# Shared tiles that load transposed rows, and an attention pipeline one step shorter

## The diff under test

- Shared tiles: ScalarE evicts the transposed rows of the second block in the layout that the products use, and stores them from its own DMA queue to `xt2`; the shared tiles load them from there into `xr`, and `x_high` and `x_rest` read `xr` instead of a bank that TensorE filled. GpSimd no longer stores `xn2`.
- Attention: products of the probabilities belong to tile s-1 instead of s-2 and gates to tile s-3, in 17 steps; scores come in halves around the transposes; the row sums of the exponentials are taken by VectorE instead of ScalarE's accumulator; K and V go to other banks, so that V's products do not wait for K's evictions.
- Second gates: the choices of the first half are counted ahead of shared tile 3; the transposes of the last 16 row tiles come with shared tiles 4 to 7 instead of 3 to 6; count, top two and places of the second half come one tile later; the VectorE work is cut up and reordered around the tiles; the end-row loads come after shared step 10 of the loading queue.

The core of the diff: first the loading queue and TensorE, then TensorE's shared tiles and ScalarE, then VectorE and GpSimd.

```diff
-            def x_load(g, par, src):
-                if known(g, 2):
-                    sp.wait_ge(xT_ps, g - 1)
+            def x_load(g, par, src, turns=None):
+                if turns is not None:
+                    sp.wait_ge(xT_ps, turns)
+                elif known(g, 2):
+                    sp.wait_ge(x_low, g - 1)
                 sp.dma_start(xr[par][:], src).then_inc(x_rows[par], 16)
...
             def shared_x(t, par):
-                x_load(G1 + t, par, rows(xn2, t))
+                sp.wait_ge(xt2_out[par], 16 * (t // 2 + 2))
+                x_load(G1 + t, par, xt2[t].rearrange("p (u d) -> p u d", u=2))
...
-            for b in range(HB, B):
-                sp.wait_ge(x2_kept[b], 16)
-            run_steps(sp, shared_step, 5, 6, GS - 4, GS - 4)
-
-
-            sp.wait_ge(rt_done, 6)
-            for e in range(E):
-                no_rows(sp.value_load(end_row[0:1, e:e + 1], min_val=e * REGION, max_val=e * REGION + T))
...
+            for t in range(5, GS - 4):
+                for b in range(HB, B):
+                    if t + 2 == 4 * b:
+                        sp.wait_ge(x2_kept[b], 16)
+                shared_step(t, t % 2)
+                if t == 10:
+                    sp.wait_ge(rt_done, 6)
+                    for e in range(E):
+                        no_rows(sp.value_load(end_row[0:1, e:e + 1], min_val=e * REGION, max_val=e * REGION + T))
...
             def kv_product(kv):
                 for q in range(NQ):
-                    if kv:
-                        pe.wait_ge(k_ev, q + 1)
+                    if kv and q == 2:
+                        pe.wait_ge(m_ev, 2)
                     for k in range(KC):
-                        last = mm(bank[q][:, 0:B * NCTX], wkv[kv][:, k, q * P:(q + 1) * P], ctxT[:, k, :],
+                        last = mm(bank[KV_BANKS[kv][q]][:, 0:B * NCTX], wkv[kv][:, k, q * P:(q + 1) * P], ctxT[:, k, :],
...
+                if A:
+                    scores(0, 0)
                 if Bs:
                     prob_t(0)
                 if A:
-                    scores(0)
-                if s in (9, 13):
-                    r = (s - 9) // 4
+                    scores(0, 1)
+                if s in (8, 12):
+                    r = (s - 8) // 4
                     count_slots(r + 1, choices(r), counts_in(bank[0], r))
-                if s >= 4:
-                    gate_turn(s - 4)
+                if s >= 3:
+                    gate_turn(s - 3)
+                folds(s, 0)
+                if s == NP_:
+                    x_turn(0, 0)
                 if Bs:
                     attend(0)
-                folds(s, 0)
-                if s == NP_ + 1:
-                    x_turn(0, 0)
+                if A:
+                    scores(1, 0)
                 if Bs:
                     prob_t(1)
                 if A:
-                    scores(1)
+                    scores(1, 1)
+                if s >= 3:
+                    gate(s - 3)
                 folds(s, 1)
-                if s >= 4:
-                    gate(s - 4)
                 if Bs:
                     attend(1)
-            for s in range(NP_ + 2):
+            for s in range(NP_ + 1):
```

```diff
                 g = G1 + t
-                x_turn(g + 1, 1 - par)
+                if not below(t, GS - 1):
+                    x_turn(g + 1, 1 - par)
                 first_product(g, par, None, 0)
                 second_product(g - 1, 1 - par, None, 0)
...
             def late_turn_step(t, par, p):
-                x_turn(G1 + t + 1, 1 - par)
                 first_product(G1 + t, par, None, 0)
...
             shared_step(2, 0)
-            late_turn_step(3, 1, HP)
-            x_turn(G1 + 5, 1)
-            pe.wait_ge(og_ready, HP + 3)
+            pe.wait_ge(og_ready, HP + 1)
             count_half(0)
-            first_product(G1 + 4, 0, None, 0)
+            first_product(G1 + 3, 1, None, 0)
+            second_product(G1 + 2, 0, None, 0)
             pe.wait_ge(rt_taken, 4)
-            turn(HP + 2)
-            second_product(G1 + 3, 1, None, 0, (0,))
-            gate2(HP + 2)
-            turn(HP + 3)
-            second_product(G1 + 3, 1, None, 0, (1,))
-            gate2(HP + 3)
-            late_turn_step(5, 1, HP + 4)
-            late_turn_step(6, 0, HP + 6)
-            x_turn(G1 + 8, 0)
-            first_product(G1 + 7, 1, None, 0)
+            for t in range(4, 8):
+                late_turn_step(t, t % 2, HP + 2 * (t - 4))
+            first_product(G1 + 8, 0, None, 0)
             pe.wait_ge(og_ready, NP_ + 1)
             count_half(1)
-            second_product(G1 + 6, 0, None, 0)
-            run_steps(pe, shared_step, 8, 8, GS, GS)
+            second_product(G1 + 7, 1, None, 0)
...
-            def x_high(g, par):
-                act.wait_ge(xT_ps, g + 1)
+            def x_high(g, par, of=None):
+                if of == "shared" or of_shared(g):
+                    act.wait_ge(x_rows[par], 16 * (g // 2 + 1))
+                    src = xr[par][:].rearrange("p u d -> p (u d)")
+                else:
+                    act.wait_ge(xT_ps, g + 1 - (GS if of else 0))
+                    src = bank[0][:]
                 if known(g, 2):
                     act.wait_ge(h_ps, 4 * (g - 1))
-                A_(x_h[par][:].rearrange("p k r -> p (k r)"), bank[0][:], ACT.Copy).then_inc(xT_ready, 1)
+                A_(x_h[par][:].rearrange("p k r -> p (k r)"), src, ACT.Copy).then_inc(xT_ready, 1)
...
-                        last = A_(head, head, ACT.Exp, bias=smax[par][u][:, h:h + 1], accum_out=ssum[u][:, h:h + 1])
+                        last = A_(head, head, ACT.Exp, bias=smax[par][u][:, h:h + 1])
...
             def half_turned(p, src, par):
                 act.wait_ge(oT_ps, p + 1)
-                A_(xnT[par][:].rearrange("p u k n -> p (u k n)"), src[:], ACT.Copy).then_inc(oT_ready, 1)
+                act.wait_ge(xt2_out[par], 16 * (p // 2 + 1))
+                A_(xnT[par][:].rearrange("p k n -> p (k n)"), src[:], ACT.Copy).then_inc(oT_ready, 1)
+                act.wait_ge(oT_ready, p + 1)
+                act.dma_start(xt2[ds(p, 1)].rearrange("o p (k n) -> p (o k) n", k=KC), xnT[par][:]).then_inc(xt2_out[par], 16)
```

```diff
-                def sums(u):
-                    v.wait_ge(exp_ready, 2 * s - 1 + u)
-                    if s >= 2:
-                        v.wait_ge(prob_ready, 2 * s - 3 + u)
+                def sums(i, u):
+                    v.wait_ge(exp_ready, 2 * i + u + 1)
+                    link(ve.tensor_reduce(ssum[u][:], score[i % 2][u][:, 0:SK].rearrange("p (h n) -> p h n", n=NK), AX.X, ALU.add))
+                    if i:
+                        v.wait_ge(prob_ready, 2 * i - 1 + u)
                     ve.reciprocal(srec[u][:], ssum[u][:]).then_inc(rec_ready, 1)
...
-            v.wait_ge(c_tanh, 1)
-            v.wait_ge(x2_in[HB], 16)
-            link(ve.tensor_tensor(x2[HB % 2], x2[HB % 2], AR[:, HB * TPB:(HB + 1) * TPB, 0:D], ALU.add))
-            x2_stats(HB)
-
+            x2_sums(HB)
+            place_front(0)
+            x_rest(G1 + 4, 0)
+            gelu_rest(G1 + 3, 1)
+            x2_root(HB)
+            shared_out_step(2, 0)
             x2_normed(HB, 0)
             x2_normed(HB, 1)
-            x_rest(G1 + 4, 0)
+            x_rest(G1 + 5, 1)
             x2_normed(HB, 2)
             x2_normed(HB, 3)
-            gelu_rest(G1 + 3, 1)
-            shared_out_step(2, 0)
-
-            x_rest(G1 + 5, 1)
-            place_half(0)
+            gelu_rest(G1 + 4, 0)
+            place_back(0)
             weigh_half(0)
-            gelu_rest(G1 + 4, 0)
             shared_out_step(3, 1)
...
                     p = HP + 4 * (b - HB) + k
                     pool.wait_ge(o_norm, p + 1)
+                    po.dma_start(AR[:, 2 * p:2 * p + 2, 0:D], xn[k][:]).then_inc(xn_out[k], 16)
+                for k in range(4):
                     xp = x2[b % 2][:, 2 * k:2 * k + 2, :]
                     po.tensor_tensor(xp, xp, sb2[:].unsqueeze(1).broadcast_to([P, 2, D]), ALU.add).then_inc(o_bias, 1)
-                    po.dma_start(rows(xn2, p), xn[k][:]).then_inc(xn_out[k], 16)
-                    po.dma_start(AR[:, 2 * p:2 * p + 2, 0:D], xn[k][:]).then_inc(xn_out[k], 16)
```

More of the change, by code:

```diff
@@ L257, in build @@
         xn_out = [sem(f"xn_out{i}") for i in range(4)]
+        xt2_out = [sem(f"xt2_out{i}") for i in range(2)]
         c_tanh = sem("c_tanh")
@@ L350, in folds_before_attend, with of_shared @@
             return 3 + 7 * b
+        def of_shared(g):
+            return isinstance(g, int) and G1 <= g < M2
         def known(s, least):
@@ L431, in _ @@
             sp.dma_start(out[T:T + SPARE, :].rearrange("(h p) d -> p h d", p=P), fill[:, :, 0:D]).then_inc(filled[0], 16)
-            for s in range(NP_ + 3):
+            for s in range(NP_ + 2):
                 copy_step(s, s % 2)
@@ L440, in _ @@
                     w2_load(0, 0, "W2a")
-                if s in (NP_ - 1, NP_):
-                    k = s - NP_ + 1
```

(78 more changed lines are left out.)

241 lines of the change are left out of this document (121 added, 120 removed).

## What the kernel has to compute

```python
def _cross_attn(text, img, mask, ...):          # 8 heads of 64, 77 + 1 keys
    x = _ln(text, ln_gamma)
    ...
    attn = jax.nn.softmax(sim, axis=-1)
    ...
    return _ln(out @ Wo, out_gamma)

activated = jnp.tanh(attended) + text
moe_out = _moe(activated, probs, w_gate, w1, w2)   # top 2 of 8, 256 places per expert and batch
return jnp.tanh(moe_out + activated)

def _L0_ffn_ref(x, ...):
    logits = x_flat @ gate_w.T
    ...                                            # top 2 of 8, no capacity
    h = jax.nn.gelu(jnp.einsum('tef,...'))
    ...
    sh = jax.nn.gelu(x_flat @ sW1 + sb1)           # the shared expert, over all rows
    out = out + sh @ sW2 + sb2

x = x + _L0_xattn_ref(_layernorm(x), ...)
x = x + _L0_ffn_ref(_layernorm(x), ...)
```

## Where the time went without the edit

| | before |
|---|---|
| time, median of 3 runs | 1350.72 us (1350.4 to 1351.12) |
| profiled execution | 1349.6 us |
| its span in the profile | 1348.1 us |
| mean granted TensorE clock | 0.989 |
| TensorE busy | 1290.3 us, 96% |
| VectorE, ScalarE, GpSimd busy | 894.2, 840.1, 583.1 us |
| chain that ended last | PE 76%, ACT 11%, DVE 4% |
| one attention step, by the repeats of the chain from 120 to 150 us | 11.7 us |

### One profiled run, no edit

One profiled execution on the slowest core, in us unless ns is written; L12 is line 12 of the kernel. 1 busy time (PEld: TensorE's weight loads), 2 busy tenths in 40 slices (PEclk: granted clock), 3 DMA queues, 4 the chain that ended last, 5 costly groups with the idle time before them and its releaser, 6 DMA issues.

```text
span 1348.1 us, 29178 instructions
## 1 busy us (share of the span) xinstructions
PE 1290.3 (96%) x10000; PEld 1247.0 (93%) x10000; DVE 894.2 (66%) x1731; ACT 840.1 (62%) x1874; POOL 583.1 (43%) x491
## 2 busy tenths in 40 slices
PE   7899998999999999999978998999999999999996
PEld 5787776899999999999978998999999999999996
DVE  3546786485555577768595542478777778777784
ACT  6777786444344443444544564688888888888883
POOL 3433567246652343553438671023333333333334
PEclk9999999899999999999989999999999999999999
DMA  9323412456665665565644544477778777778774
GB/s 306 107 99 114 143 65 82 151 152 185 183 170 138 186 169 174 145 184 165 171 142 161 182 169 145 149 230 234 221 221 244 242 234 222 220 232 246 234 235 75
DMA packets 126080, 240.24 MB, mean 178 GB/s; under 512 B 18384, under 2 KB 103232, under 8 KB 111680
## 3 DMA queue, kind: packets, MB, share of 16 engines
q1 hardware_dynamic: 92960, 189.56, 41.9%
q0 software_dynamic: 32608, 49.70, 17.6%
q10 hardware_dynamic: 448, 0.17, 0.1%
HBM read 170.03 MB, written 65.16 MB: 174 GB/s over the span
## 4 chain that ended last, share of the span: by engine, by line
PE 76%; ACT 11%; DVE 4%; POOL 3%; DMA 3%; issue 2%; SPq 1%; POOLq 0%; ACTq 0%; DVEq 0%
PE bank L739 66%; ACT area L991 6%; PE bank L703 3%; PE bank L645 3%; POOL xs L1833 1%; ACT area L984 1%; ACT AR L964 1%; ACT xt L971 1%; PE bank L591 1%; PE bank L692 1%; DMA mask<-in_mask 1%; DMA xr<-xs 1%; PE bank L583 0%; PE bank L782 0%; DVE w_l L1337 0%
## 5 line engine op out<-in xcount | busy, mean ns | idle before, releaser
L739 PE MATMUL bank<-x_h,w_h 128*128 128x256 f32 x1392 | 402.8, 289 | 1.9 <-DVE h_l L1561 1.2
L739 PE MATMUL bank<-w_h,h_h 128*128 128x256 f32 x1392 | 396.8, 285 | 0.0
L739 PE MATMUL bank<-x_h,w_l 128*128 128x256 f32 x1392 | 395.4, 284 | 0.0
L739 PE MATMUL bank<-x_l,w_h 128*128 128x256 f32 x1392 | 395.2, 284 | 0.0
L739 PE MATMUL bank<-w_l,h_h 128*128 128x256 f32 x1392 | 395.2, 284 | 0.0
L739 PE MATMUL bank<-w_h,h_l 128*128 128x256 f32 x1392 | 395.2, 284 | 0.0
L1337 DVE TENSOR_TENSOR w_l<-raw,w_h 128x1024 fp32r<-128x1024 f32 x224 | 267.8, 1250 | 18.5 <-ACT w_h L945 18.5
L739 PEld LDWEIGHTS bank<-x_h,w_h 128*128 128x128 f32 x1392 | 268.7, 193 | 2.6 <-DVE x_l L1342 1.0
L739 PEld LDWEIGHTS bank<-w_h,h_h 128*128 128x128 f32 x1392 | 268.7, 193 | 0.0
L739 PEld LDWEIGHTS bank<-x_l,w_h 128*128 128x128 f32 x1392 | 268.6, 193 | 0.0
L739 PEld LDWEIGHTS bank<-w_l,h_h 128*128 128x128 f32 x1392 | 268.5, 193 | 0.0
(11 more groups left out here) (238 smaller groups left out, 1680.8 us busy)
## 6 DMA issues: line engine op xcount, KB each, us to landing
raw<-in_W1b SPq DMA_DIRECT2D x39, 1024.0 KB
raw<-in_W2b SPq DMA_DIRECT2D x39, 1024.0 KB, 5.3
xr<-xs SPq DMA_DIRECT2D x71, 256.0 KB, 4.7
raw<-in_W1a SPq DMA_DIRECT2D x16, 1024.0 KB
raw<-in_W2a SPq DMA_DIRECT2D x16, 1024.0 KB, 5.1
xs<-fill SPq DMA_DIRECT2D x12, 680.0 KB, 6.0
b2b<-in_b SPq DMA_DIRECT2D x39, 128.0 KB, 4.4
X<-in_x SPq DMA_DIRECT2D x4, 1024.0 KB, 11.4
```

Source lines behind the costliest of these rows:

```text
L739: last = mm(dst, lhs(c, p), rhs(c, q), start=(c == 0 and n == 0), stop=(c == chunks - 1 and n == 2))
```

## Expected

The prediction took TensorE as the bound, busy for 1,290.3 of 1,348.1 us. Its gains summed to 36 us, less 4 us for new waits, giving 1,318 us, with a range of 1,304 to 1,334 us.

## Timing with the edit

New time over old: 0.9751, so faster.

The kernel after takes 1317.2 us (median of 4 runs, 1315.5 to 1319.95), the kernel before 1350.92 us in the same comparison; the ratio is 0.9751, with a 95% interval of 0.9729 to 0.9773. The profiled execution took 1315.5 us, with a span of 1314.0 us.

What follows compares the result with a forecast made beforehand.

Steps and rivals of the forecast that it cites:

- new waits: In the shorter attention pipeline and where the second half's scatters start a tile later: may take 4 us back.
- TensorE as the bound: Whole kernel: TensorE is busy for 1,290.3 of 1,348.1 us, so gains must come from its work, waits or low clock.
- Transposes taken away: Shared tiles: rows arrive transposed, so 15 of 16 load turns vanish, each nearer 0.45 us; 7 us gained.
- Second gates a tile later: Shared tiles: turning rows one tile later gives VectorE time to norm them, ending TensorE's 10.3 us wait; 11 us with clock.
- Loads of the shared rows and the place of the end rows: Shared rows no longer wait behind GpSimd's scatters and end-row loads come earlier; 5 us from 6.7 us of waits and slower clock.
- Attention's step: Attention: ScalarE loses accumulator reads, about 3.1 us a step, so TensorE sets the step; 0.5 us in 14 steps, 7 us.
- One step less in the drain: End of attention: one pipeline step fewer, where the clock is 0.67 for 10 us; perhaps 5 us gained.
- the split banks: Attention: K and V in separate banks; 1 us gained.

## Looking back

### Why the prediction was right in its sum and wrong in one mechanism

The main cause of the measured 33.7 us is that TensorE, busy for 96% of the kernel before, lost waits, and with them time at a low clock, that the order of other engines' work had imposed on it. Of the 34.1 us between the two spans, 21.2 are idle time, which fell from 57.8 to 36.6 us; the other 12.9 are busy time, of which 64 transposes that are gone make 5.9 us (their busy time when they are put back) and the rest, by difference, matmuls that no longer run at a low clock. Most of the gain, 22.6 us, came in the 16 shared tiles. With the second gates alone in their old order there, a wait of 10.4 us for normed rows came back and the stage grew by 12.4 us; with the end-row loads alone late in the loading queue a wait of 6.5 us for rows came back and it grew by 8.2 us; with the transposes' time alone put back it grew by 5.5 us. These make 26.1 us, more than 22.6; each is good to 3 us, and they need not add up, since each is measured with the others removed. All of attention's order and the first loads put back cost 11.8 us.

- The forecast was 36 us less 4 us for new waits, 1,318 us; measured 1317.2 us. TensorE as the bound held: routed tiles, which the change hardly touches, took 479.6 us before and after, and nothing gained ahead was waited away.
- Transposes taken away, forecast as 7 us for 15 turns: it was 16 turns, and their time put back cost 4.9 us (5.5 us in the stage, 5.9 us of busy time, which is 0.37 us a turn instead of 0.45). The mechanism held; the term was too large by 1 to 2 us because a turn was.
- Second gates a tile later, forecast as 11 us with the clock: 12.4 us in the stage, 9.3 us in the whole kernel. The mechanism held: VectorE was busy for 9.5 of 10 us while TensorE waited for its normed rows. The later turns and the new order of VectorE's work were only put back together.
- Loads of the shared rows and the place of the end rows, forecast as 5 us: the end rows alone are 8.2 us in the stage, 7.3 us in the whole. The price of the other queue order was not seen at all: with the waits for the kept rows (which GpSimd stores for the last two batches) also early the stage lost 20.8 us. The kernel before has these waits in the same place, and there TensorE waited only 2.2 us for shared rows ahead of the end rows; that it turned the last rows one tile earlier then is the likely reason and was not tried. That ScalarE stores the rows instead of GpSimd was not tried alone either. The Trainium skill, "DMA: Bandwidth & Descriptors", section "Issuing engines are not separate DMA queues", says that issuing from several engines only saves the time of issuing. No run here shows it by itself: 256 KB of these rows land 2.3 or 2.4 us after ScalarE's issue, and 3.2 or 2.7 us after GpSimd's before, but their layout and place changed too.
- Attention's step, forecast as 7 us because ScalarE would be freed of 3.1 us of accumulator reads a step: the step that failed. The steps of the last twelve tiles shrank by 4.9 us (0.41 us each, against 0.5), but with the reads back on ScalarE alone the kernel took 1317.2 us, and with the scores in one piece as well 1317.7 us. The reads were also taken for more than twice their size: they overlap the Exps, and putting all 256 back added 23.0 us to ScalarE's busy time, 1.4 us a step. What shortened the step was, for the larger part, where the work stands: with ScalarE's copies of the turned probabilities behind the normalization of a text tile again (on top of these two) the twelve steps took 3.4 us more. TensorE's product waits for exactly these copies (12.0 us before, 4.3 us after). Whether taking the reads away would have done as much in the old order was not run; there they lay on the chain of waits. The Trainium skill, "PSUM — Partial Sum Buffer", section "Engine vs sequencer instructions", says that ScalarE's, VectorE's and GpSimd's queues are strict first in, first out; the trace agrees: in the kernel before the copies start at 127.36 us, just as the normalization ahead of them ends.
- One step less in the drain, forecast as 5 us, and the split banks 1 us: TensorE went from its last score to its first expert product in 16.8 instead of 23.7 us, but 4.6 us of that had moved to the front, where the first four steps now hold one tile more; net with the twelve steps, 7.2 us. The drain was also read wrongly: the 10 us at a clock of 0.67 (250 to 260 us) lay behind the first expert product at 240.5 us, while from 200 to 250 us the clock was at 1.00. They belong to the late load of tile 2's rows. The kernel after loads these ahead of the last copy step, which the forecast did not name, and with the old order of these loads put back the first experts took 4.1 us longer. The split banks were not tried alone.
- New waits, forecast as 4 us: TensorE waits 5.0 us for GpSimd's scaling of the probabilities at the ends of the shorter pipeline, and 2.2 us for VectorE's work on the second gates in the shared tiles.

So the sum was met in part by luck. Up to the first product the forecast was 13 us, or 9 less the new waits; measured 7.2 us. In the first experts it had nothing, and 4.3 us came. In the shared tiles it had 23 us, and 22.6 came, with the end rows 3 us larger and the transposes 1 to 2 us smaller than forecast.

### What to carry to other kernels

Where one engine is near 100% busy, look at its remaining waits by stage and ask of each which instruction stands ahead of the one waited for, in the queue of the engine that is late: moving it can make the removal of work needless. Here, with the copies early, 1.4 us a step of ScalarE's work could come or go at no cost. Count such work by how much later the next instruction starts with it, not by its duration. Price a wait of TensorE with the slow clock behind it: here one stage grew by 12.4 us where its waits grew by 8.2, another by 8.2 us where they grew by about 7. Reorderings on different queues belong together: test each with the others in place, since waits in a queue that the kernel before bore cost about 12 us, by difference, once the gates came later.

### What was not expected of the hardware

The accumulator reads of ScalarE last 193 ns each but made the next Exp start only 0.09 us later (0.34 instead of 0.25 us), and they cost no time at all in the new order; VectorE's two sums that replace them take 0.80 us each and cost none either. TensorE's granted clock was 0.66 in the 10 us around a single wait of 6.5 us and 0.50 around one of 10.2 us, so it had been at its lower level, 1.2 of 2.4 GHz, for a good part of those stretches, and it was back at 1.00 in the slice after the first and at 0.93 in the slice after the second.
